# Graph attention on one core: eight of 32 score tiles masked by VectorE, value products in pairs of groups

**Profiler page.** How to read it: one execution, slowest core, us unless ns; L and a number is a source line. 1 busy time by engine, 2 the same in 40 slices (tenths; PEclk the granted TensorE clock), 3 DMA queues, 4 the chain that set the end, 5 groups by cost and what they waited for, 6 DMA issues and landing times.

```text
span 642.8 us, 9476 instructions
## 1 busy us (share of the span) xinstructions
PE 609.4 (95%) x3144; PEld 279.6 (44%) x3144; DVE 412.5 (64%) x765; ACT 463.2 (72%) x761; POOL 461.2 (72%) x161
## 2 busy tenths in 40 slices
PE   3499999999999999999999999999999999999993
PEld 1245544444444544444444544445444444444331
DVE  1495656757676676756676676766677576765473
ACT  3228686877787787877778688777878777877562
POOL 4001688977797888967898878977899678989601
PEclk9559999999999999999999999999999999999998
DMA  8945853677536963578526874478536785340011
GB/s 267 247 160 190 219 168 97 214 200 213 166 99 219 231 190 116 179 191 219 180 89 213 223 202 150 125 211 217 174 98 214 204 217 171 105 128 18 17 33 34
DMA packets 61312, 106.20 MB, mean 165 GB/s; under 512 B 9424, under 2 KB 26448, under 8 KB 61264
## 3 DMA queue, kind: packets, MB, share of 16 engines
q1 hardware_dynamic: 60688, 104.03, 55.7%
q10 hardware_dynamic: 576, 1.57, 1.1%
HBM read 75.96 MB, written 4.46 MB: 125 GB/s over the span
## 4 chain that ended last, share of the span: by engine, by line
PE 87%; POOL 2%; ACT 1%; issue 1%; DMA 1%; DVE 0%; ACTq 0%; SPq 0%; POOLq 0%; DVEq 0%
PE heads_acc L385 19%; PE job L400 19%; PE scores L375 18%; PE scores L376 18%; PE job L426 5%; PE job L406 4%; PE job L413 2%; POOL prob_sums L264 2%; PE job L434 2%; ACT y_norm L509 1%; DMA x_t<-x_cols 1%; ACT probs L456 0%; ACT mask L486 0%; POOL rstd L349 0%; ACT values L470 0%
## 5 line engine op out<-in xcount | busy, mean ns | idle before, releaser
L531 DVE CUSTOM_DVE_ANT_0 masked_scores<-job,mask 128x1024 bf16<-128x1024 f32 x256 | 308.4, 1224 | 115.9 <-PE job L400 110.3
L456 ACT ACTIVATE probs<-scores 128x512 f32<-128x512 f32 x512 | 283.6, 598 | 109.6 <-PE scores L376 108.8
L264 POOL TENSOR_TENSOR prob_sums<-prob_sums,probs 128x2048 f32<-128x2048 f32 x60 | 274.6, 4576 | 11.7 <-ACT probs L456 5.1
L376 PE MATMUL scores<-q_stack,k_stack 97*128 97x512 f32 x512 | 277.9, 585 | 0.0
L264 POOL TENSOR_TENSOR prob_sums<-probs 128x2048 f32<-128x2048 f32 x30 | 137.6, 4586 | 133.7 <-ACT probs L456 85.4
L375 PE MATMUL scores<-mask_cols,minus_ident 128*128 128x512 bf16 x512 | 199.8, 390 | 0.3 <-ACT probs L456 0.3
L400 PE MATMUL job<-k_stack,q_stack 96*128 96x512 f32 x512 | 175.1, 431 | 15.3 <-DMA k_stack<-k_lo 10.7
L385 PE MATMUL heads_acc<-probs,values 128*32 128x512 f32 x1024 | 138.0, 604 | 0.0
L400 PEld LDWEIGHTS job<-k_stack,q_stack 96*128 96x128 f32 x512 | 95.0, 199 | 89.6 <-issue 60.2
L375 PEld LDWEIGHTS scores<-mask_cols,minus_ident 128*128 128x128 bf16 x512 | 49.7, 97 | 170.4 <-ACT probs L456 90.5
L376 PEld LDWEIGHTS scores<-q_stack,k_stack 97*128 97x128 f32 x512 | 102.9, 201 | 4.9 <-issue 4.6
(11 more groups left out here) (40 smaller groups left out, 252.9 us busy)
## 6 DMA issues: line engine op xcount, KB each, us to landing
adj_in<-adj SPq DMA_DIRECT2D x64, 512.0 KB, 4.1
adj_cols_in<-adj_cols SPq DMA_DIRECT2D x64, 512.0 KB, 4.8
q_stack<-q_hi SPq DMA_DIRECT2D x64, 128.0 KB, 2.8
k_stack<-k_hi SPq DMA_DIRECT2D x56, 128.0 KB, 2.9
x_t<-x_cols SPq DMA_DIRECT2D x8, 512.0 KB, 5.8
q_stack<-q_lo SPq DMA_DIRECT2D x32, 128.0 KB, 2.8
x_res<-x SPq DMA_DIRECT2D x16, 256.0 KB, 5.5
out<-y_norm SPq DMA_DIRECT2D x16, 256.0 KB, 2.3
```

The lines of the kernel that those rows point to most:

```text
L264: ops.tensor_tensor(prob_sums[:, i].rearrange("p h n -> p (h n)"), before.rearrange("p h n -> p (h n)"), probs[:, g % RING].rearrange("p h ...
L376: nc.tensor.matmul(bank[:], k_stack[par][:, h, mt * P:mt * P + P], q_stack[par][:, half, h, :], start=False, stop=True).then_inc(scores_re ...
L456: nc.scalar.activation(probs[:, (t // H) % RING, t % H, :], scores[(s * TILES + t) % 3][:], ACT.Exp, scale=SCALE).then_inc(probs_ready, 1)
L531: nc.vector.tensor_tensor_reduce(out=masked_scores[:, slot, :], in0=job[slot][:], in1=mask[:, c, :], scale=1.0, scalar=LOWEST, op0=ALU.sub ...
```

**Timings so far.**

- median of 3 runs: 644.33 us (643.94 to 645.96)
- the profiled execution, its own time: 644.8 us
- its span, first to last instruction: 642.8 us
- TensorE products busy: 609.4 us, 95% of the span
- VectorE busy: 412.5 us, 64%
- ScalarE busy: 463.2 us, 72%
- GpSimd busy: 461.2 us, 72%
- chain that ended last: TensorE 87%, of it `heads_acc` 19%, max jobs 19%, mask products 18%, score products 18%
- mean granted TensorE clock: 0.969 of full

**Computes.**

```python
Q = einsum('bnd,hde->bhne', x, Wq); K = ...Wk; V = ...Wv      # x (8,1024,128), W (4,128,32)
scores = einsum('bhne,bhme->bhnm', Q, K) / sqrt(32)
scores = where(adj[:, None] > 0, scores, -inf)
heads = einsum('bhnm,bhme->bhne', softmax(scores, -1), V)
out = layernorm(x + concat(heads) @ Wo.T + bo)
```

**Change tried.** VectorE masks the score tiles in `BY_VECTOR`: TensorE leaves their mask product out, VectorE subtracts the mask from the tile in its PSUM bank, and ScalarE's exponential waits for that. The value products of two groups stand together behind tiles 3, 11, 19 and 27 (those of the last two groups of a step behind tile 3 of the next); in the last step group 6 comes behind tile 31 by itself. `TABLE` is a new list: among other things the denominators' products move from tile 7 to tile 8. The making of a column mask now waits for the exponentials of the tiles that read the buffer before, where it waited for their products.

```diff
--- before.py
+++ after.py
@@ -19,17 +19,20 @@
 
 
 TABLE = [
-    (0, ("max", 1, 1, 0)), (0, ("mask", 1, 2)), (2, ("max", 1, 1, 1)), (3, ("max", 1, 1, 2)), (3, ("drain",)),
-    (3, ("add", 1)), (4, ("mask_cols", 1, 0)), (5, ("max", 1, 1, 3)), (5, ("mask_cols", 1, 1)), (6, ("q",)),
-    (6, ("copy", "q")), (7, ("low", "q")), (7, ("denoms",)), (10, ("turn", "denoms")), (10, ("max", 1, 2, 0)),
-    (10, ("mask", 1, 3)), (10, ("max", 1, 2, 1)), (12, ("max", 1, 2, 2)), (12, ("recip",)), (12, ("norm", 2)),
-    (13, ("k",)), (13, ("copy", "k")), (13, ("low", "k")), (14, ("v",)), (14, ("copy", "v")), (15, ("max", 1, 2, 3)),
-    (16, ("max", 1, 3, 0)), (18, ("max", 1, 3, 1)), (19, ("max", 1, 3, 2)), (21, ("max", 1, 3, 3)),
-    (21, ("mask", 2, 0)), (21, ("shift",)), (22, ("max", 2, 0, 0)), (23, ("mask_cols", 1, 2)), (23, ("add", 2)),
-    (23, ("shift_row",)), (24, ("max", 2, 0, 1)), (24, ("divide",)), (24, ("add", 3)), (25, ("mask_cols", 1, 3)),
-    (26, ("max", 2, 0, 2)), (28, ("mask", 2, 1)), (28, ("add", 5)), (28, ("project",)), (29, ("add", 6)),
-    (29, ("add", 7)), (31, ("pow",)), (31, ("max", 2, 0, 3)),
+    (0, ("max", 1, 1, 0)), (1, ("mask", 1, 2)), (2, ("max", 1, 1, 1)), (2, ("mask_cols", 1, 0)),
+    (3, ("max", 1, 1, 2)), (5, ("mask", 1, 3)), (5, ("max", 1, 1, 3)), (6, ("q",)), (6, ("copy", "q")),
+    (7, ("drain",)), (7, ("add", 1)), (7, ("low", "q")), (8, ("denoms",)), (8, ("mask_cols", 1, 1)),
+    (9, ("turn", "denoms")), (9, ("max", 1, 2, 0)), (9, ("mask", 2, 0)), (10, ("k",)), (10, ("v",)),
+    (10, ("copy", "k")), (10, ("copy", "v")), (10, ("low", "k")), (11, ("recip",)), (12, ("max", 1, 2, 1)),
+    (12, ("add", 2)), (13, ("max", 1, 2, 2)), (15, ("max", 1, 2, 3)), (16, ("divide",)), (17, ("norm", 2)),
+    (17, ("max", 1, 3, 0)), (18, ("max", 1, 3, 1)), (19, ("max", 1, 3, 2)), (20, ("max", 1, 3, 3)), (22, ("shift",)),
+    (22, ("add", 3)), (23, ("mask_cols", 1, 2)), (23, ("max", 2, 0, 0)), (24, ("add", 5)), (24, ("max", 2, 0, 1)),
+    (25, ("shift_row",)), (26, ("max", 2, 0, 2)), (26, ("mask_cols", 1, 3)), (27, ("mask", 2, 1)), (27, ("project",)),
+    (29, ("add", 6)), (30, ("max", 2, 0, 3)), (31, ("add", 7)), (31, ("pow",)),
 ]
+
+
+BY_VECTOR = (2, 3, 7, 10, 11, 18, 19, 27)
 
 
 def build_kernel(nc, x, x_cols, adj, adj_cols, wq, wk, wv, wo_t, bo, out):
@@ -98,12 +101,14 @@
         items = []
         for j in range(TILES):
             items.append(("scores", j))
-            if j % H == H - 1:
-                g = j // H - 1
-                if g >= 0:
-                    items.append(("values", s, g))
-                elif s >= 1:
-                    items.append(("values", s - 1, MT - 1))
+
+            g = j // H - 1
+            if j % (2 * H) == H - 1 and g >= 0:
+                items += [("values", s, g - 1), ("values", s, g)]
+            elif j == H - 1 and s >= 1:
+                items += [("values", s - 1, MT - 2), ("values", s - 1, MT - 1)]
+            elif j == TILES - 1 and s == LAST:
+                items.append(("values", s, g))
             items += after[j]
         return items
 
@@ -204,6 +209,7 @@
         job_full = [sem(f"job_full{i}") for i in range(2)]
         job_free = [sem(f"job_free{i}") for i in range(2)]
         scores_ready = sem("scores_ready")
+        scores_masked = sem("scores_masked")
         probs_ready = sem("probs_ready")
         values_done = sem("values_done")
         hi_ready = sem("hi_ready")
@@ -372,9 +378,10 @@
                     if done > 0:
                         pe.wait_ge(probs_ready, done)
                     bank = scores[(s * TILES + t) % 3]
-                    nc.tensor.matmul(bank[:], minus_ident[:], mask_cols[:, s % 2, mt, :], start=True, stop=False)
+                    if t not in BY_VECTOR:
+                        nc.tensor.matmul(bank[:], minus_ident[:], mask_cols[:, s % 2, mt, :], start=True, stop=False)
                     nc.tensor.matmul(bank[:], k_stack[par][:, h, mt * P:mt * P + P], q_stack[par][:, half, h, :],
-                                     start=False, stop=True).then_inc(scores_ready, 1)
+                                     start=t in BY_VECTOR, stop=True).then_inc(scores_ready, 1)
                 if kind == "values":
                     at, g = item[1], item[2]
                     pe.wait_ge(probs_ready, at * TILES + H * (g + 1))
@@ -448,7 +455,10 @@
                 kind, slot = item[0], n % 2
                 if kind == "scores":
                     t = item[1]
-                    act.wait_ge(scores_ready, s * TILES + t + 1)
+                    if t in BY_VECTOR:
+                        act.wait_ge(scores_masked, s * len(BY_VECTOR) + sorted(BY_VECTOR).index(t) + 1)
+                    else:
+                        act.wait_ge(scores_ready, s * TILES + t + 1)
                     if t % H == 0 and s * MT + t // H >= RING:
 
                         act.wait_ge(values_done, s * MT + t // H - RING + 1)
@@ -491,7 +501,7 @@
                     act.wait_ge(fills, FILLS)
                     if to >= 2:
 
-                        act.wait_ge(scores_ready, (to - 2) * TILES + (2 * i + 2) * H)
+                        act.wait_ge(probs_ready, (to - 2) * TILES + (2 * i + 2) * H)
                     nc.scalar.activation(mask_cols[:, to % 2, 2 * i:2 * i + 2, :], adj_cols_in[:, i % 2], ACT.Relu,
                                          scale=-MASKED, bias=masked[:]).then_inc(mask_cols_made, 1)
                 if item == ("low", "k") and s == -1:
@@ -521,6 +531,13 @@
 
             def part(s, item, n):
                 kind, slot = item[0], n % 2
+                if kind == "scores" and item[1] in BY_VECTOR:
+                    t = item[1]
+                    dve.wait_ge(scores_ready, s * TILES + t + 1)
+                    dve.wait_ge(mask_cols_made, PAIRS * (s + 1))
+                    bank = scores[(s * TILES + t) % 3]
+                    nc.vector.tensor_tensor(bank[:], bank[:], mask_cols[:, s % 2, t // H, :], ALU.subtract
+                                            ).then_inc(scores_masked, 1)
                 if kind in ("max", "project"):
                     dve.wait_ge(job_full[slot], uses(n) + 1)
                 if kind == "max":
```

**Predicted.** TensorE was taken to bound the kernel: 29.4 us of mask products and about 8 of boundaries saved, some 37 us, less 6 to 13 us of new waits, net about 28; predicted 615 us, range 603 to 632.

**Effect.** Faster: a run takes 3.2% less time than it did.

| | before | after |
|---|---|---|
| median | 645.14 us (4 runs) | 623.72 us (4 runs, 622.23 to 626.92) |
| ratio | | 0.9675, 95% interval 0.9631 to 0.9718 |
| the profiled execution, its own time | 644.8 us | 623.58 us |
| its span | 642.8 us | 621.6 us |
| TensorE products busy | 609.4 us | 579.0 us |

The change makes the kernel 21.4 us faster. Of the span of 642.8 us TensorE was idle for 33.4 us; of 621.6 us it is idle for 42.6. So 30.4 us of products' time went and 9.2 us of idle time came.

What follows compares the result with a forecast made beforehand.

Steps and rivals of the forecast that it cites:

- What bounds the kernel: Two mid-kernel windows, about one step each: TensorE busy in all 38 us, its products alone forming the chain of waits.
- The mask products: All 16 steps: 8 mask products per step leave TensorE, each holding the chain 0.23 us, so 29.4 us go.
- The boundaries of the value products: Value products in four blocks instead of eight: 0.1 to 0.25 us for each of three boundaries, 5 to 12 us, middle 8.
- What comes back: New waits from VectorE's subtractions at masked tiles: 0.4 to 0.8 us per step, 6 to 13 us in all.
- VectorE's order: Subtractions can stand behind a 1.22 us max; tiles 17 to 20 need 6.3 us of VectorE where TensorE has about 5.3.
- The strongest counter-case: At 128 masked tiles, late scores and job buffers cost 0.3 us each, taking back 37 us; no change 0.03, slower 0.05.

**Why the prediction was right, and what it had wrong inside.**

The forecast was 615 us in a range of 603 to 632; measured were 623.7 us, 21.4 us less than before. The direction and the bounding engine were right, and the saved products and boundaries were sized about right in the steps that TensorE bounds. But the time that came back as new waits was 17 us where 6 to 13 were forecast, and most of it came from another place. With every term of the forecast at its worst (29.4 and 5 us gone, 13 back) the sum is 623 us, so the range up to 632 held by the room it had above its own terms. The middle terms add up to 616, not 615.

**What bounds the kernel, forecast as TensorE throughout: right in the middle, not at the end.** TensorE's products made up the whole chain of waits in the middle of the run before, and shortening them shortened the kernel. But the forecast took the saving in all 16 steps, and near the end of the kernel before, GpSimd's adds already held the chain for 14 us:

```profile
590.00 4.58 POOL prob_sums L264
...
599.43 4.56 POOL prob_sums L264
```

**The mask products, forecast as 29.4 us: right in the steps where nothing else interfered.** The same kernel with all masks left on TensorE, pairs and new list kept, took 635.2 us, and its steps without projections 35.2 us; with VectorE's masking they take 33.5, a saving of 1.7 us where eight products of 0.235 us leave the chain. Over the whole run the masking brought only 11.5 us, and 21.3 us when the late transfers described below were out of the way as well (613.9 us).

**The boundaries of the value products, forecast as 5 to 12 us, 8 in the middle: right.** Pairs and new list together brought 9.3 us. The traces show how: a single group holds TensorE from its first product to the next other one for 1.00 us, a pair for about 1.85 instead of 2.00, and each block is entered 0.08 us late (0.51 us from a score product to the block, where another product follows after 0.43). That is 0.22 us for each pair, 14 us in 63 pairs; measured with all masks on TensorE and the copy of the accumulator placed where nothing waits for it, pairs took the kernel from 648.8 to 635.2 us, 13.6 less. The new list with single groups and that copy at tile 3 was 4 us slower than before; the denominators' products, which now stand alone, are part of it: the chain gives them 1.87 us instead of 1.75. The Trainium skill, in TensorEngine Tiling (Array Packing), section Key Properties, says that "Changing tiling mode (not just tile) drains the TensorE". The traces agree: value products write 32 columns of the array and the rest 128, and time is lost where the two kinds meet; between value and denominators' products, which both write 32 columns, none is: in the kernel before, the latter start 0.88 us behind a value group, where a mask product starts 1.00 us behind.

**What comes back, forecast as 6 to 13 us (0.4 to 0.8 a step) from VectorE's order: the step that missed.** Against 29.4 us of mask products and 9.3 us of pairs and list, 17 us came back. VectorE's order cost about 0.2 us a step in the middle. The largest part, 9.8 us, had nothing to do with it, and the forecast had no term for it:

- *Late pieces of the K stack, 9.8 us.* In a step with projections SyncE issues 12 transfers of 128 KB that fill the Q stack of the next graph, then two mask transfers of 512 KB, then 12 pieces of the K stack. A K piece then lands 5.3 us after its issue, where it took 2.9 before. The first max jobs of the next graph stand behind tiles 23 and 24. In one such step:

```profile
290.30 0.59 PE L383 MATMUL scores<-q_stack,k_stack 97*128 97x512 f32 x1
291.54 0.70 PE L407 MATMUL job<-k_stack,q_stack 96*128 96x512 f32 x2 [0.65 <-DMA k_stack<-k_lo]
292.08 0.39 PE L382 MATMUL scores<-mask_cols,minus_ident 128*128 128x512 bf16 x1
292.12 0.59 PE L383 MATMUL scores<-q_stack,k_stack 97*128 97x512 f32 x1
293.15 0.70 PE L407 MATMUL job<-k_stack,q_stack 96*128 96x512 f32 x2 [0.45 <-DMA k_stack<-k_lo]
```

  These are the changed kernel's products in the timeline. A max job starts 0.43 us behind a score product as a rule; here it starts 1.24 and 1.03 us behind: 1.4 us lost in the step. Six of the seven steps with projections lost 1.2 to 1.8 us like this and one 0.1. With one mask transfer issued behind the K pieces of three heads, the other behind all of them, and nothing else moved, a K piece landed in 2.4 us, the waits were gone and the kernel took 613.9 us; with the refill left out altogether it took 614.1 us. So the late pieces are the cause, and the two mask transfers ahead of them made them late. They did so in two ways that no run separates: pieces landed 3 us later after their issue, and the first was issued about 1.2 us later. In the one step that lost only 0.1 us the pieces landed as slowly (5.2 us) but were issued about 1 us earlier than in the others, so about 1 us decided it. With all masks on TensorE the pieces took as long to land, and no product waited: the delay cost nothing until the step became shorter than the transfers' own chain. That is why masking by VectorE gained next to nothing in most steps with projections. The Trainium skill, in DMA: Bandwidth & Descriptors, section Queues, rings and completion order, says that the transfers of one issuing engine share one ring on each of the 16 DMA engines and are taken in ring order. The two landing times, 5.3 and 2.4 us, agree with that.
- *The last two steps, about 5 us.* From the denominators' products of the last step but one to the end, the kernel took 71.4 us with VectorE's masking and 70.0 us with all masks on TensorE (550.2 to 621.6 and 564.8 to 634.8 us in the two traces), where 16 mask products of 0.235 us would have saved 3.8. The last step but one took 31.3 us instead of 31.7, the last one up to the final denominators' products 22.1 instead of 20.4. The chain of waits of the changed kernel there:

```profile
561.56 0.62 DVE scores L539
562.20 0.61 ACT probs L466
562.86 9.11 POOL prob_sums L270 x2
572.10 4.58 POOL prob_sums L270
576.82 4.56 POOL prob_sums L270
...
591.06 2.25 DVE prob_sums L270
593.31 0.63 DVE scores L539
593.96 0.61 ACT probs L466
```

  GpSimd's adds set the pace of the first of these steps, as they did before the change, so there was little to save. In the last VectorE makes the adds itself and a masked tile waits behind one: this is VectorE's order too, in a step that the forecast did not look at. With single groups the last step took 22.2 us with VectorE's masking and 20.3 without, on the old list 23.0 and 20.8: the masking costs about 2 us there each time. No run with TensorE's masks in the last two steps alone was made, so the cause rests on the traces.
- *VectorE's order in the other 14 steps, what the prediction had named.* It is there and small in this list: 1.7 us gained a step of 1.9, with one or two max jobs held up by 0.25 us. Summed over 14 steps this is about 3 us. The three parts make 18 us, within 1 us of the 17 that came back.

**The strongest counter-case, VectorE's order eats everything and the kernel ends near 646 us: not here, but close by.** The same eight tiles masked by VectorE on the old list with single groups took 656.4 us, 12 us more than before; the weight loads of max jobs waited 43.3 us for VectorE there and 21.0 us in the changed kernel. On the new list with single groups the masking gained 6.2 us, with pairs 11.5 us, and with single groups no product waited for a K piece between 100 and 560 us. So list and pairs both carry the masking; the work taken off TensorE is the same in all of them. That a pair does it by the 1.85 us of other work that it gives TensorE behind a masked tile fits the waits (between 100 and 560 us the weight loads of max jobs waited 24.5 us for VectorE's maxima on the old list, 16.3 on the new one with single groups, 6.1 with pairs), but no run shows it by itself.

**The main cause of the 21.4 us** is thus that TensorE, which bounds the kernel, has less to do: pairs of value groups save 13.6 us of boundaries (the list alone costs 4.4), and moving a quarter of the mask products to VectorE saves 11.5 us of a nominal 30, with 9.8 us more held back by K pieces issued behind mask transfers.

**What to carry to other kernels.**

When the bounding engine loses work, look at every transfer it will meet and at the transfers issued ahead of it on the same queue: one that landed just in time is next to bound, and moving two prefetches behind it brought 9.8 us here, nearly as much as the new masking itself. Work moved to an engine that runs in order pays by its place in the list: the same 128 subtractions cost 12 us on the old list with single groups, gained 6.2 us on the new list with single groups and 11.5 us with pairs. A saving per step counts only in the steps that the relieved engine bounds; look at the first and last steps by themselves. When groups are moved together, ask what each waits for: a copy that is harmless behind tile 7 while the first group stands at tile 11 cost over 30 us with that group at tile 7.

**What the runs showed of the hardware.**

A short standstill of TensorE sometimes cost more than its length. In the run with the new list, single groups and all masks on TensorE, TensorE waited for the copy of the accumulator once in a step, 15 times, mostly 1.67 to 1.83 us. Around one such wait of 1.83 us its mean granted clock was 1.00 from 330 to 334 us, 0.64 over the next 3 us and 0.79 over 3 more, so it stood at 1.2 GHz for a part of them, and the value group took 1.93 us where it takes 1.06. That happened behind four of fourteen such waits (0.50 to 0.54 over the 3 us from the group's start); behind the other ten, four of them as long, the clock stayed at 1.00. What decides between them no run here shows. In the steady part such a step was 1.1 to 1.3 us longer than the like steps whose clock stayed up. The kernel took 680.9 us, and 648.8 with the copy four tiles earlier: of these 32 us the waits on record are 25.9, and by that difference four drops of the clock make some 5. The Trainium skill, in TensorE: Matmul & The Clock Gate, section What's actually happening, calls 1.2 GHz the default state that activity lifts; the granted clock in these rows agrees, as it fell behind idle time and rose again with products running.
